# Attended values kept in columns and divided there; three weight subtractions of the first layer moved from VectorE to GpSimd

## The chip, the cores and the metric

One NeuronCore of a Trainium2 chip runs the whole program. The metric is the device time of one launch in microseconds (us). The engines are TensorE (PE, with its weight loads shown as PEld), VectorE (DVE), ScalarE (ACT), GpSimd (POOL) and SyncE (SP), which here only issues DMAs. Each has its own instruction stream; they meet through semaphores.

## What is computed

The input x is 625 tokens of 512 numbers. After a layer norm it goes through two branches that are added up: two layers of a linear-attention transformer ("mix"), and one graph layer with edge softmax ("gnn"). A mixture-of-experts feed-forward layer follows. The change touches only the attention of the two mix layers:

```python
qp = softmax_kernel(q, proj[i], True)      # 625 x 256 features per head, 8 heads of 64
kp = softmax_kernel(k, proj[i], False)
k_sum = kp.sum(axis=2)
d_inv = 1.0 / jnp.einsum('bhnm,bhm->bhn', qp, k_sum)
ctx = jnp.einsum('bhnm,bhnd->bhmd', kp, v)
o = jnp.einsum('bhmd,bhnm,bhn->bhnd', ctx, qp, d_inv)
x = x + o @ Wo[i] + bo[i]
y = layernorm(x, ln2_g[i], ln2_b[i])
h = jax.nn.gelu(y @ W1[i] + b1[i], approximate=False)
x = x + h @ W2[i] + b2[i]
```

## The kernel before

**Whole program.** The loop over `L` runs the three layers one after the other: L = 0 and 1 are the mix layers, L = 2 the graph layer. Tokens are held either in rows (five tiles of 125 tokens on the partitions) or in columns (512 features as four blocks `k` of 128 partitions, 625 tokens along). A projection needs its left side in columns. Each large product is made of three products of fp32r parts: high times high, high times low, low times high. The low part of a weight chunk is `W - WHIGH`, a subtraction over 128x2048 elements (`low_part`, line 1545, on VectorE; chunk 0 is subtracted by GpSimd, line 1044). The low part of activations is made the same way (`low_columns`, line 1539).

**The head loop of a mix layer** goes over eight heads `h`. The order in every engine is the order of the code; there is no scheduler. TensorE per head: `context` (line 567) multiplies key features and values into 65 rows, 64 values and one row with the sum of the features. `context_turned` (line 574) transposes that to 128x65 twice. `attend` (line 585) multiplies it with the query features, which gives the 64 attended values and the denominator as 65 rows by 625 tokens, in two pieces `c` of 375 and 250 tokens. `attended_turned` (line 593) turns these back to rows, five transposes. Around that stand `queries_turned` (line 639) and the feature products of the next pair of heads (`features`, line 559).

VectorE per head: copies `CTXT` (line 1739) and `CTX` (line 1743) out of PSUM, three copies of turned queries (line 1724), for each pair of heads the maxima of the query features (`q_max`, line 1683) and the bias `NQ` that ScalarE's exponentials wait for (line 1689), the additions to two heads' key features (`key_features`, line 1728), and `take_o`: a reciprocal of 125x5 denominators (line 1717) and a product over 125x320 (line 1718). In odd heads 1, 3 and 5 it ends with a `low_part` of chunk 3, 4 or 5.

ScalarE per head: two copies of the attended values out of PSUM (line 1303, the only reader of those banks), exponentials of query features (line 1283) and key features (line 1290).

**Behind the loop** the attended values, now in rows, are transposed again into columns under the tag `oT` (line 466), copied out of PSUM, split in high and low parts (`from_column_form`, `low_columns`), and only then the product with Wo can start (`rows_product`, line 480, one tile of 125 tokens after the other, 12 matmuls each). VectorE adds each tile to the residual (line 1861), takes its statistics and normalizes it for the next transposes (`y2`).

**GpSimd's queue** in layer 0: the DMAs that fill tables with zeros, a `partition_all_reduce` (line 1067), and then the scatter of edge values, which waits for work of layer 0's feed-forward part.

PSUM has eight banks in two rings of four: RA is drained by ScalarE, RV by VectorE. A job takes the next bank of its ring, and TensorE waits until the job four places earlier is drained.

Of the kernel before, what the change touches and what calls it, by code (L numbers as in the profile page):

```python
# [30 lines left out]
ALU = mybir.AluOpType  # L31
# [75 lines left out]
def gps_layer(nc, A, out):  # L107
    ctx = ExitStack()
    with ctx:
# [43 lines left out]
        CTX = sb("CTX", [128, 2, 2, DH + 1])  # L153
# [21 lines left out]
        REC = sb("REC", [P, 2, T])  # L175
# [26 lines left out]
        OCOL = YTFREE[0:DH + 1, 0:2 * N].rearrange("p (s n) -> p s n", s=2)  # L202
# [11 lines left out]
        O = Z  # L214
# [52 lines left out]

        w_high, w_low, col_high, col_low = sem("w_high"), sem("w_low"), sem("col_high"), sem("col_low")
# [137 lines left out]
        def col_form(tag, L):  # L406

            return 3 * L + (("y1", "y2") if L == GNN else ("y1", "oT", "y2")).index(tag)
# [5 lines left out]
        def z_of(tag, L):  # L414
            return ZG if (tag, L) == ("y2", GNN) else Z
# [19 lines left out]
        def _(pe):  # L435
# [21 lines left out]
            def transposes(tag, L, src, c):  # L457

                t0, t1 = FORMS[c]
                if tag != "oT":  # L460
                    wait(z_ready, z_count(tag, L, t1))
# [12 lines left out]
            def rows_product(job, chunk, t, high=YHIGH, low=YLOW):  # L474

                b = bank_for(RV, job)
                w = chunk % WSLOTS
                for k in range(KD):
# [3 lines left out]
                ins.then_inc(RV.filled, 1)  # L482
# [37 lines left out]
            for L in range(LAYERS):  # L520
# [27 lines left out]
                if L != GNN:  # L548
# [40 lines left out]
                    def attended_turned(h):  # L589
                        ready(RA, ("ocol", L, h, 1))  # L590
                        b = bank_for(RV, ("o", L, h))
                        for t in range(T):
                            ins = pe.transpose(b[0:P, t * (DH + 1):(t + 1) * (DH + 1)], OCOL[:, h % 2, t * P:(t + 1) * P],
                                               ident[0:DH + 1, 0:DH + 1])
                        ins.then_inc(vec_filled, 1)
# [52 lines left out]
                    for h in range(H):  # L648
# [3 lines left out]
                        if h % 2 == 0:  # L652
                            if h:
                                attended_turned(h - 1)
# [7 lines left out]
                        else:  # L662
# [3 lines left out]
                            attended_turned(h - 1)  # L666
# [4 lines left out]
                    attended_turned(H - 1)  # L671
                    ready(RV, ("o", L, H - 1))
# [1487 lines left out]
```

## Time and profile before

| | |
|---|---|
| median of 3 runs | 1121.58 us (1120.95 to 1121.82) |
| the profiled execution | 1122.31 us, its span 1120.3 us |
| TensorE busy | 1006.6 us (90% of the span) |
| VectorE busy | 683.2 us (61%) |
| ScalarE busy | 542.0 us (48%) |
| GpSimd busy | 279.3 us (25%) |

The span is from the first to the last instruction on the core; the device time of that execution lies 2.0 us above it. Busy shares are means over stages with different limits, so the head loop and its end have to be read by themselves.

### The profile page before, as it was taken

Reading aid. Unit: us, or ns where it says so; the run is one execution under the profiler, and the core shown is the slowest. Engines: PE = TensorE matmul, PEld = TensorE weight load, DVE = VectorE, ACT = ScalarE, POOL = GpSimd, SP = SyncE. Lnnn points to the kernel's source line nnn. Section 1 sums busy time; section 2 is a strip of 40 time slices with the busy share of each in tenths; the row PEclk is TensorE's granted clock in tenths of the full one; section 3 lists DMA queues with packets and bytes.
Section 4 is the critical chain, followed back from the end, with each engine's and each line's share of the span. In section 5 each row is a group of like instructions: output and inputs, shape, how many; then the busy total and the mean of one; then the engine's idle time right before and its main releaser. Section 6 shows DMA issues by size and latency. Waiting matters only on the chain.

```text
span 1120.3 us, 15881 instructions
## 1 busy us (share of the span) xinstructions
PE 1006.6 (90%) x5995; PEld 751.4 (67%) x5995; DVE 683.2 (61%) x1282; ACT 542.0 (48%) x917; POOL 279.3 (25%) x237
## 2 busy tenths in 40 slices
PE   2889879799999999899999988989999898999893
PEld 2866557788878665588889866768888643444341
DVE  7766767767774678573445489958444772444344
ACT  2466534433425664263333479846332223666561
POOL 6102100044433445544441134310000050000004
PEclk9999999899999999999999999989999999999897
DMA  8995401132233121123336546122420786679925
GB/s 248 240 242 185 162 1 38 38 78 49 69 86 96 2 39 3 2 61 81 77 79 154 149 127 160 41 67 76 147 75 1 287 285 200 213 241 371 334 90 166
DMA packets 97627, 141.69 MB, mean 126 GB/s; under 512 B 47524, under 2 KB 47646, under 8 KB 96928
## 3 DMA queue, kind: packets, MB, share of 16 engines
q1 hardware_dynamic: 38942, 84.03, 22.0%
q0 software_dynamic: 49568, 40.52, 16.6%
q10 hardware_dynamic: 9042, 16.13, 4.6%
q8 instruction: 49, 0.80, 0.3%
q14 instruction: 26, 0.21, 0.1%
HBM read 111.58 MB, written 28.88 MB: 125 GB/s over the span
## 4 chain that ended last, share of the span: by engine, by line
PE 67%; DVE 15%; ACT 7%; issue 6%; DMA 2%; POOL 2%; ACTq 1%; SPq 1%; POOLq 0%; DVEq 0%
PE bank L491 20%; PE bank L780 14%; PE bank L480 6%; PE bank L893 5%; PE bank L559 2%; PE bank L907 2%; PE bank L684 2%; PE bank L585 2%; PE bank L696 2%; PE bank L708 2%; PE bank L818 2%; DMA EWS<-in_L_ffn_expert_w_dram 2%; DVE WLOW L1545 1%; PE bank L639 1%; ACT EXPB L1283 1%
## 5 line engine op out<-in xcount | busy, mean ns | idle before, releaser
L1074 POOL DMA_INDIRECT pair_table<-ATTRS,idx x80 | 168.0, 2100 | 303.1 <-DMA pair_table<-ATTRS,idx 201.9
L491 PE MATMUL bank<-YHIGH,WHIGH 128*128 128x314 f32 (+1 forms) x576 | 181.2, 315 | 12.3 <-DVE YLOW L1539 5.3
L491 PE MATMUL bank<-YHIGH,WLOW 128*128 128x314 f32 (+1 forms) x576 | 178.0, 309 | 0.0
L491 PE MATMUL bank<-YLOW,WHIGH 128*128 128x314 f32 (+1 forms) x576 | 178.0, 309 | 0.0
L491 PEld LDWEIGHTS bank<-YHIGH,WHIGH 128*128 128x128 f32 x576 | 110.6, 192 | 16.4 <-issue 11.4
L491 PEld LDWEIGHTS bank<-YLOW,WHIGH 128*128 128x128 f32 x576 | 110.3, 191 | 0.2
L491 PEld LDWEIGHTS bank<-YHIGH,WLOW 128*128 128x128 f32 x576 | 110.2, 191 | 0.0
L1359 ACT ACTIVATE ARENA<-bank,COLS 128x314 f32<-128x314 f32 (+1 forms) x96 | 49.6, 522 | 119.4 <-PE bank L491 119.3
L893 PE MATMUL bank<-EWS,ZB 128*64 x288 | 100.1, 490 | 3.1 <-issue 1.8
L780 PE MATMUL bank<-WHIGH,HTHIGH 128*125 128x512 f32 x240 | 96.2, 401 | 0.0
L780 PE MATMUL bank<-WHIGH,HTLOW 128*125 128x512 f32 x240 | 95.2, 397 | 0.0
L780 PE MATMUL bank<-WLOW,HTHIGH 128*125 128x512 f32 x240 | 95.2, 397 | 0.0
L1545 DVE TENSOR_TENSOR WLOW<-W,WHIGH 128x2048 fp32r<-128x2048 f32 x35 | 81.2, 2321 | 6.0 <-ACT WHIGH L1199 6.0
L1199 ACT CAST WHIGH<-W 128x2048 fp32r<-128x2048 f32 x36 | 68.2, 1909 | 32.3 <-DMA W<-in_L_mix_W_dram 14.8
L893 PEld LDWEIGHTS bank<-EWS,ZB 128*64 128x64 f32 x288 | 38.0, 137 | 56.2 <-issue 56.2
L895 PE MATMUL bank<-EW1B,ZB 128*64 128x384 f32 x216 | 73.0, 488 | 0.0
L1947 DVE TENSOR_TENSOR HTLOW<-ARENA,HTHIGH 128x625 fp32r<-128x625 f32 x48 | 38.3, 806 | 44.0 <-ACT HTHIGH L1383 44.0
L1922 DVE TENSOR_TENSOR MX<-bank,MX 125x512 f32<-125x512 f32 x40 | 27.4, 689 | 51.1 <-PE bank L780 51.1
L907 PE MATMUL bank<-EWS,PROJ 128*64 x108 | 52.0, 619 | 4.2 <-ACT PROJ L1474 4.2
L780 PEld LDWEIGHTS bank<-WHIGH,HTLOW 128*125 128x125 f32 x240 | 44.8, 187 | 11.6
L780 PEld LDWEIGHTS bank<-WHIGH,HTHIGH 128*125 128x125 f32 x240 | 44.9, 187 | 10.8
L780 PEld LDWEIGHTS bank<-WLOW,HTHIGH 128*125 128x125 f32 x240 | 44.9, 187 | 10.7
(345 smaller groups left out, 2136.8 us busy)
## 6 DMA issues: line engine op xcount, KB each, us to landing
EWS<-in_L_ffn_expert_w_dram SPq DMA_DIRECT2D x16, 1536.0 KB, 12.5
W<-in_L_mix_W_dram SPq DMA_DIRECT2D x16, 1024.0 KB, 5.4
EWS<-in_L_ffn_expert_w_dram SPq DMA_DIRECT2D x16, 768.0 KB, 14.7
pair_table<-zero POOLq DMA_DIRECT2D x5, 2441.4 KB, 45.0
ARENA<-pair_table POOLq DMA_DIRECT2D x5, 2187.5 KB, 11.4
W<-in_L_gnn_W_dram SPq DMA_DIRECT2D x8, 1024.0 KB, 5.3
YT<-turn_rows ACTq DMA_DIRECT2D x34, 194.0 KB, 5.4
slot_in<-zero POOLq DMA_DIRECT2D x18, 256.0 KB, 3.8
```

Of the source, the lines that this page charges most:

```text
L480: ins = pe.matmul(b[0:P, :], X[:, k, t * P:(t + 1) * P], Wp[:, w, k, :], start=(k == 0 and i == 0), stop=(k == KD - 1 and i == 2))
L491: ins = pe.matmul(b[:, 0:n], Wp[:, w, k, m * 128:(m + 1) * 128], X[:, k, n0:n0 + n], start=(k == 0 and i == 0), stop=(k == KD - 1 and i == 2))
L780: ins = pe.matmul(b[0:P, :], X[:, f % 8, t * P:(t + 1) * P], Wp[:, ch % WSLOTS, f % 4, :], start=(f % 4 == 0 and i == 0), stop=(f % 4 == 3 ...
L893: pe.matmul(H_BANK[s][half][0:BLOCK, 0:NI], x_a, EW1[:, bass.ds(slot, 1), k, half * NI:(half + 1) * NI], start=(k == 0), stop=(k == KD - 1))
L895: ins = pe.matmul(H_BANK[s][half][BLOCK:ROWS_TURN, 0:NI], x_b, EW1B[k][:, half * NI:(half + 1) * NI], start=(k == 0), stop=(k == KD - 1))
L907: pe.matmul(O_BANK[0:BLOCK, :], t_a, EW2[:, bass.ds(slot, 1), k, :], start=(k == 0), stop=(k == KI - 1))
L1074: pool.indirect_dma_start(out=pair_table[:, :], out_offset=bass.IndirectOffsetOnAxis(ap=idx[:, j:j + 1], axis=0), in_=VC[:, j, :], in_offs ...
L1199: nc.scalar.copy(WHIGH[:, c % WSLOTS, :, :], weight(c)).then_inc(w_high, 1)
L1359: nc.scalar.activation(HT[:, f % 8, n0 + skip:n0 + n], b[:, skip:n], ACT.Gelu, bias=col("b1", L, f))\
L1545: V.tensor_tensor(WLOW[:, c % WSLOTS, :, :], weight(c), WHIGH[:, c % WSLOTS, :, :].bitcast(F32), ALU.subtract)\
L1922: V.tensor_tensor(dst[:, t, :], b[0:P, :], dst[:, t, :], ALU.add).then_inc(vec_drained, 1)
L1947: V.tensor_tensor(HTLOW[:, f % 8, :], HT[:, f % 8, :], HTHIGH[:, f % 8, :].bitcast(F32), ALU.subtract).then_inc(hid_low, 1)
```

## The change

1. `CTX`, the turned context of a head, becomes 128 columns wide. Even heads put the 64 values in columns 0 to 63 and the denominator's column, repeated 64 times, in 64 to 127; odd heads the other way round. `attend` so gives 128 rows: the 64 attended values on the partitions where the column form wants them, and the denominator 64 times on the other half.
2. ScalarE copies both halves out of PSUM: the denominators to `DENP`, the values to `OT`, which is the column form for the pair of heads k = h // 2 (two copies per piece in place of one).
3. `attended_turned` and `take_o` are gone. Once per pair VectorE takes the reciprocal of 128x625 denominators and multiplies (`ot_part`); ScalarE makes the high part (`ot_high_part`), VectorE the low part (`ot_low_part`). The last pair is done in two pieces of 375 and 250 tokens.
4. The `oT` transposes, copies and splits behind the loop are gone. TensorE begins the first two tiles of the product with Wo with the blocks k = 0, 1, 2 and adds k = 3 when it is there.
5. In layer 0 the low parts of chunks 3, 4 and 5 are made by GpSimd, behind the `partition_all_reduce`. In layer 1 they stay on VectorE.
6. The normalized rows `y2` get another place in SBUF.

The core of the diff:

```diff
+        DENP = YTFREE[:, 0:2 * N].rearrange("p (s n) -> p s n", s=2)
+        CTX = YTFREE[:, 2 * N + 2 * NF:2 * N + 4 * NF].rearrange("p (s m e) -> p s m e", s=2, m=2)
+        OT, OLOW, OHIGH = ZB[:, 0:KD * N].rearrange("p (k n) -> p k n", k=KD), AGGLOW, HTLOW[:, 0:KD, :]
+        OT_PARTS = [(k, 0, N) for k in range(KD - 1)] + [(KD - 1, *columns(c)) for c in range(2)]
...
 # TensorE
-                                ins = pe.matmul(b[0:DH + 1, 0:n1 - n0], CTX[:, h % 2, mh, :], QPT[h % 2][:, mh * N + n0:mh * N + n1],
+                                ins = pe.matmul(b[:, 0:n1 - n0], CTX[:, h % 2, mh, :], QPT[h % 2][:, mh * N + n0:mh * N + n1],
-                            if h:
-                                attended_turned(h - 1)
-                            attended_turned(h - 1)
-                    attended_turned(H - 1)
-                    ready(RV, ("o", L, H - 1))
...
-                    transposes("oT", L, O, 0)
-                    transposes("oT", L, O, 1)
-                    transposes("oT", L, O, 2)
+                    begun = [bank_for(RV, ("x1", L, t)) for t in range(2)]
+                    wait(ot_low, ot_count(L, KD - 1))
+                    for t in range(2):
+                        rows_part(begun[t], c0 + 3, t, range(KD - 1), OHIGH, OLOW)
...
 # GpSimd, behind partition_all_reduce
+            for c in range(3, 6):
+                if c == 3:
+                    pool.wait_ge(w_low, 3)
+                pool.wait_ge(w_high, c + 1)
+                nc.gpsimd.tensor_tensor(WLOW[:, c % WSLOTS, :, :], weight(c), WHIGH[:, c % WSLOTS, :, :].bitcast(F32), ALU.subtract)\
+                    .then_inc(w_low, 1)
...
 # ScalarE
+                    def ot_high_part(i):
+                        k, n0, n1 = OT_PARTS[i]
+                        wait(ot_ready, ot_count(L, i + 1))
+                        nc.scalar.copy(OHIGH[:, k, n0:n1], OT[:, k, n0:n1]).then_inc(ot_high, 1)
...
-                            nc.scalar.copy(OCOL[:, h % 2, n0:n1], b[0:DH + 1, 0:n1 - n0]).then_inc(act_drained, 1)
+                            at, den_at = DH * (h % 2), DH * (1 - h % 2)
+                            nc.scalar.copy(DENP[at:at + DH, h // 2 % 2, n0:n1], b[den_at:den_at + DH, 0:n1 - n0])
+                            nc.scalar.copy(OT[at:at + DH, h // 2, n0:n1], b[at:at + DH, 0:n1 - n0]).then_inc(act_drained, 1)
...
+                        if h % 2 == 0 and h:
+                            ot_high_part(h // 2 - 1)
...
 # VectorE
-                    def take_o(h):
-                        b = fill_of(("o", L, h))
-                        o = b[0:P, 0:T * (DH + 1)].rearrange("p (t e) -> p t e", t=T)
-                        then(V.reciprocal(REC[:, h % 2, :], o[:, :, DH]))
-                        V.tensor_tensor(O[:, :, h * DH:(h + 1) * DH], o[:, :, 0:DH],
-                                        REC[:, h % 2, :].unsqueeze(2).to_broadcast([P, T, DH]), ALU.mult).then_inc(vec_drained, 1)
+                    def ot_part(i):
+                        k, n0, n1 = OT_PARTS[i]
+                        wait(act_drained, RA.count(("ocol", L, 2 * k + 1, 0 if n1 < N else 1)))
+                        then(V.reciprocal(DENP[:, k % 2, n0:n1], DENP[:, k % 2, n0:n1]))
+                        V.tensor_tensor(OT[:, k, n0:n1], OT[:, k, n0:n1], DENP[:, k % 2, n0:n1], ALU.mult).then_inc(ot_ready, 1)
+                    def ot_low_part(i):
+                        k, n0, n1 = OT_PARTS[i]
+                        wait(ot_high, ot_count(L, i + 1))
+                        V.tensor_tensor(OLOW[:, k, n0:n1], OT[:, k, n0:n1], OHIGH[:, k, n0:n1].bitcast(F32), ALU.subtract).then_inc(ot_low, 1)
...
+                            V.tensor_copy(CTX[:, h % 2, :, at:at + DH], turned[:, :, 0:DH])
+                            V.tensor_copy(CTX[:, h % 2, :, den_at:den_at + DH], turned[:, :, DH:DH + 1].to_broadcast([128, 2, DH])).then_inc(vec_drained, 1)
...
                         if h % 2 == 0:
-                            if h:
-                                take_o(h - 1)
                             take_context()
                             for i in range(3):
                                 take_queries(h + 1, i)
+                            if h:
+                                ot_part(h // 2 - 1)
+                            if h + 2 == H:
+                                ot_low_part(0)
+                                ot_low_part(1)
                             if h + 2 < H:
                                 for g in range(2):
                                     q_max(h // 2 + 1, g)
                                     q_bias(h // 2 + 1, 2 * g, 2 * g + 2, 1)
...
-                        if h in (1, 3, 5):
+                        if L and h in (1, 3, 5):
                             low_part(WPER * L + {1: 3, 3: 4, 5: 5}[h])
-                    take_o(H - 1)
+                    ot_low_part(2)
+                    ot_part(3)
+                    ot_part(4)
+                    ot_low_part(3)
+                    ot_low_part(4)
```

Three places in the instruction streams follow, with the line numbers of the kernel they come from. First VectorE in layer 0, from the end of head 1 to the bias that closes head 2's own work, before the change (`YT<-bank` of 65x256 is the copy `CTXT`, `TRB` holds the turned queries, `QM` the maxima, `NQ` the bias):

```order
77 L1545 TENSOR_TENSOR WLOW<-W,WHIGH 128x2048
78 L1739 COPY YT<-bank 65x256
79 L1717 RECIPROCAL REC<-bank 125x5
80 L1718 TENSOR_TENSOR ZB<-bank,REC 125x5x64
81 L1743 COPY CTX<-bank 128x130
82 L1724 TENSOR_SCALAR TRB<-bank 128x500 x2
83 L1724 TENSOR_SCALAR TRB<-bank 128x250
84 L1683 TENSOR_REDUCE QM<-bank 125x2 x2
85 L1689 SCALAR_TENSOR_TENSOR NQ<-QM,DG 125x2x2
```

And in the changed kernel, where `CTX` and the denominators `DENP` lie in the space of YT and `OT` in that of ZB:

```order
77 L1759 COPY YT<-bank 65x256
78 L1765 COPY YT<-bank 128x2x64
79 L1766 COPY YT<-bank 128x2x64
80 L1744 TENSOR_SCALAR TRB<-bank 128x500 x2
81 L1744 TENSOR_SCALAR TRB<-bank 128x250
82 L1733 RECIPROCAL YT<-YT 128x625
83 L1734 TENSOR_TENSOR ZB<-ZB,YT 128x625
84 L1699 TENSOR_REDUCE QM<-bank 125x2 x2
85 L1705 SCALAR_TENSOR_TENSOR NQ<-QM,DG 125x2x2
```

The subtraction and the small reciprocal with its product are gone ahead of the queries' copies, and a reciprocal and a product over 128x625 stand between those copies and the maxima.

Second, VectorE from head 6 to the end of the loop in the changed kernel, layer 0 (`AGGLOW<-ZB,HTLOW` is the low part of `OT`, since OLOW and OHIGH share those spaces):

```order
121 L1733 RECIPROCAL YT<-YT 128x625
122 L1734 TENSOR_TENSOR ZB<-ZB,YT 128x625
123 L1739 TENSOR_TENSOR AGGLOW<-ZB,HTLOW 128x625 x2
124 L1759 COPY YT<-bank 65x256
125 L1765 COPY YT<-bank 128x2x64
126 L1766 COPY YT<-bank 128x2x64
127 L1739 TENSOR_TENSOR AGGLOW<-ZB,HTLOW 128x625
128 L1733 RECIPROCAL YT<-YT 128x375
129 L1734 TENSOR_TENSOR ZB<-ZB,YT 128x375
130 L1733 RECIPROCAL YT<-YT 128x250
131 L1734 TENSOR_TENSOR ZB<-ZB,YT 128x250
132 L1739 TENSOR_TENSOR AGGLOW<-ZB,HTLOW 128x375
```

Ahead of head 7's `CTXT` copy (row 124) now stand one reciprocal, one product and two subtractions over 128x625.

Third, GpSimd's stream in the changed kernel, behind the zero-filling DMAs of layer 0 (an ISA row without names prepares the engine for another kind of instruction):

```order
28 L1065 DMA slot_out<-zero 128x10x512
29 L1068 ISA
30 L1068 ISA emaxa<-emax 125x8
31 L1073 ISA
32 L1073 TENSOR_TENSOR WLOW<-W,WHIGH 128x2048 x3
33 L1081 DMA pair_table<-ATTRS,idx 390753x8 x80
```

Rows 31 and 32 are new; before, the scatter of row 33 followed directly on row 30.

## Rows read from the trace of the kernel before

**Rows 1.** VectorE in time, heads 2 and 3 of layer 0.
```profile
113.67 0.41 DVE L1739 COPY YT<-bank 65x256 f32<-65x256 f32 x1
...
114.63 0.28 DVE L1743 COPY CTX<-bank 128x130 f32<-128x130 f32 x1
114.95 1.59 DVE L1724 TENSOR_SCALAR TRB<-bank 128x500 f32<-128x500 f32 x3
118.75 1.29 DVE L1683 TENSOR_REDUCE QM<-bank 125x2 f32<-125x512 f32 x2 [2.21 <-PE bank L559]
120.08 0.16 DVE L1689 SCALAR_TENSOR_TENSOR NQ<-QM,DG 125x4 f32<-125x4 f32 x1
...
125.12 1.55 DVE L1728 TENSOR_SCALAR ARENA<-ARENA 125x1280 f32<-125x1280 f32 x2
...
128.38 0.82 DVE L1767 TENSOR_TENSOR ATTRS<-ATTRS,emaxa 125x640 f32<-125x640 f32 x1
129.11 2.28 DVE L1545 TENSOR_TENSOR WLOW<-W,WHIGH 128x2048 fp32r<-128x2048 f32 x1
131.31 0.41 DVE L1739 COPY YT<-bank 65x256 f32<-65x256 f32 x1
```

**Rows 2.** TensorE in the same pair: context of head 4, then head 3 turned.
```profile
127.31 2.32 PE L567 MATMUL bank<-ARENA,V 125*65 125x256 f32 x10
129.47 0.66 PE L593 MATMUL bank<-ident,YT 65*125 65x65 f32 x5
```

**Rows 3.** VectorE's context copies of heads 4, 6 and 7 in layer 1.
```profile
432.00 0.41 DVE L1739 COPY YT<-bank 65x256 f32<-65x256 f32 x1
...
448.91 0.41 DVE L1739 COPY YT<-bank 65x256 f32<-65x256 f32 x1
...
455.10 0.42 DVE L1739 COPY YT<-bank 65x256 f32<-65x256 f32 x1 [3.32 <-PE bank L567]
```

**Rows 4.** Both loops' ends: last attend, first Wo product, first residual addition.
```profile
155.61 2.32 PE L585 MATMUL bank<-TRB,CTX 128*65 128x375 f32 x8
...
165.15 0.79 PE L480 MATMUL bank<-WHIGH,YHIGH 128*125 128x512 f32 x1 [2.83 <-DVE YLOW L1539]
...
167.54 0.49 DVE L1851 CAST EXPB<-ATTRS 125x640 bf16<-125x640 f32 x1
...
170.19 0.68 DVE L1861 TENSOR_TENSOR MX<-bank,MX 125x512 f32<-125x512 f32 x1
...
456.30 2.32 PE L585 MATMUL bank<-TRB,CTX 128*65 128x375 f32 x8
...
470.38 0.69 DVE L1861 TENSOR_TENSOR MX<-bank,MX 125x512 f32<-125x512 f32 x1 [2.06 <-PE bank L480]
```

**Rows 5.** Stretch of first Wo products: us, busy (count), clock, DMA share, GB/s.
```profile
165.20:168.60 3.40, 3.40 (x8) 2.71 (x9) 2.69 (x5) 2.15 (x3) 0.00 (x0) 0.51 0.00 0
```

**Rows 6.** VectorE's reciprocals and one tensor_tensor: ns min/median/max.
```profile
L1522 DVE RECIPROCAL rstd<-sd x25: 162/163/166, 172.2 to 876.8; 125x1 f32<-125x1 f32 x25
L1812 DVE RECIPROCAL rden<-rden x20: 165/165/166, 640.1 to 731.4; 125x2 f32<-125x2 f32 x20
L1570 DVE RECIPROCAL rstd<-sd x1: 190/190/190, 10.2 to 10.2; 125x5 f32<-125x5 f32 x1
L1575 DVE TENSOR_TENSOR rstd_z<-rstd_x,rstd x1: 165/165/165, 11.4 to 11.4; 125x5 f32<-125x5 f32 x1
```

**Rows 7.** Groups by line with shapes near the new ones: busy us, mean ns.
```profile
L1947 DVE TENSOR_TENSOR HTLOW<-ARENA,HTHIGH 128x625 fp32r<-128x625 f32 x48 | 38.3, 806 | 44.0 <-ACT HTHIGH L1383 44.0
L1303 ACT COPY YT<-bank 65x375 f32<-65x375 f32 x16 | 7.4, 465 | 38.7 <-PE bank L585 38.7
```

**Rows 8.** GpSimd's subtraction, VectorE beside it, GpSimd's last work before the loop's end.
```profile
13.06 4.80 POOL L1044 TENSOR_TENSOR WLOW<-W,WHIGH 128x2048 fp32r<-128x2048 f32 x1 [9.95 <-ACT WHIGH L1199]
...
L1577 DVE TENSOR_SCALAR ZB<-XN,mv,rstd_z x5: 542/543/4730, 11.6 to 13.4; 125x512 f32<-125x512 f32 x5
...
120.59 0.40 POOL L1067 PARTITION_ALL_REDUCE emaxa<-emax  x1 [6.00 <-issue]
```

More of the change, by code:

```diff
@@ L152, in gps_layer @@
         spare = sb("spare", [P, 1])
-        CTX = sb("CTX", [128, 2, 2, DH + 1])
         ident = sb("ident", [128, 128])
@@ L174, in gps_layer @@
         NQ = sb("NQ", [P, H, T])
-        REC = sb("REC", [P, 2, T])
         EDGEN = placed("EDGEN", [128, 5 * EB])
@@ L406, in col_form, with ot_count @@
         def col_form(tag, L):
-            return 3 * L + (("y1", "y2") if L == GNN else ("y1", "oT", "y2")).index(tag)
+            return 2 * L + ("y1", "y2").index(tag)
+        OT_PARTS = [(k, 0, N) for k in range(KD - 1)] + [(KD - 1, *columns(c)) for c in range(2)]
+        def ot_count(L, parts):
+            return len(OT_PARTS) * L + parts
         Z_ORDER = [("y1", 0), ("y2", 0), ("y1", 1), ("y2", 1), ("y1", 2), ("y2", 2), ("yf", 0)]
@@ L414, in z_of @@
         def z_of(tag, L):
-            return ZG if (tag, L) == ("y2", GNN) else Z
+            return Z if tag != "y2" else ZG if L == GNN else ZA
         def z_count(tag, L, tiles):
@@ L459, in transposes @@
                 t0, t1 = FORMS[c]
-                if tag != "oT":
-                    wait(z_ready, z_count(tag, L, t1))
+                wait(z_ready, z_count(tag, L, t1))
                 for k in range(KD):
@@ L472, in column_form_ready, with rows_part @@
                 wait(col_low, 3 * col_form(tag, L) + 2 + c)
-            def rows_product(job, chunk, t, high=YHIGH, low=YLOW):
-                b = bank_for(RV, job)
+            def rows_part(b, chunk, t, ks, high, low):
                 w = chunk % WSLOTS
-                for k in range(KD):
+                for k in ks:
                     for i, (X, Wp) in enumerate(high_low(high, low, WHIGH, WLOW)):
@@ L481, in rows_product @@
                                         start=(k == 0 and i == 0), stop=(k == KD - 1 and i == 2))
-                ins.then_inc(RV.filled, 1)
+                return ins
+            def rows_product(job, chunk, t, high=YHIGH, low=YLOW):
+                rows_part(bank_for(RV, job), chunk, t, range(KD), high, low).then_inc(RV.filled, 1)
             def columns_product(ring, job, chunk, m, c):
@@ L737, in _ @@
                     if L != GNN:
-                        column_form_ready("oT", L, 0 if t < CHUNKS[0][1] else 1)
-                        rows_product(("x1", L, t), c0 + 3, t)
+                        wait(ot_low, ot_count(L, KD if t < CHUNKS[0][1] else KD + 1))
+                        if t < 2:
+                            rows_part(begun[t], c0 + 3, t, range(KD - 1, KD), OHIGH, OLOW).then_inc(RV.filled, 1)
+                        else:
+                            rows_product(("x1", L, t), c0 + 3, t, OHIGH, OLOW)
                     else:
@@ L1351, in _ @@
                 if L != GNN:
-                    for c in range(3):
-                        from_column_form("oT", L, c)
+                    for c in range(2):
+                        ot_high_part(KD - 1 + c)
                 begin_form("y2", L)
@@ L1756, in _ @@
                             take_context()
-                            take_o(h - 1)
                             if h + 1 < H:
@@ L1842, in _ @@
                                         ALU.subtract).then_inc(agg_low, 1)
-                if L != GNN:
-                    for c in range(3):
-                        from_column_form("oT", L, c)
-                        low_columns("oT", L, c)
                 dve.wait_ge(vec_step, resid_step)
@@ L1934, in _ @@
                     for c in {2: (6,), 8: (8,), 10: (9,), 12: (10,), 14: (11,)}.get(f, ()):
+                        wait(w_low, WPER * L + c)
                         low_part(WPER * L + c)
```

14 lines of the change are left out of this document (4 added, 10 removed).

## The prediction

> **What bounds the kernel now.** I read the groups by line, then VectorE and TensorE in order of time through the head loops, then the ends of both loops, and last every reciprocal and every GpSimd instruction.
>
> In the loop no engine is full; the engines hand work round. A pair of heads takes 16.91 us (from one even head's context copy to the next, 432.00 to 448.91 [rows 3]); in layer 0 the pair of heads 2 and 3 takes 17.64 [rows 1], as the edge subtraction stands in it too. The reader is to see two things in [rows 1]. From 116.54 to 118.75 VectorE waits 2.21 us for TensorE's features: the only real hole in an even head. And behind the copies of head 3 come the edge subtraction and the weight subtraction, until 131.31, while TensorE had the context of head 4 ready at 129.63 and only `attended_turned` (0.66) to do after it [rows 2]. So the subtraction of 2.28 us is partly on the path: about 1 us per pair.
>
> At the end of the loop attend is done at 157.93 and the first product with Wo starts at 165.15; the first residual addition comes 12.26 us after attend in layer 0 and, with 458.62 and 470.38, 11.76 in layer 1 [rows 4]. The first products also run at the lower of TensorE's two clocks (1.2 GHz): 0.51 of full speed was granted after that pause [rows 5].
>
> **The change, part by part.**
>
> *The division.* Per layer it needs reciprocals of 128x625 three times, of 128x375 once and of 128x250 once. The trace has none wider than five elements, and those rows carry the forecast [rows 6]: 163 ns for one element, 165 for two, 190 for five, while another instruction over five takes 165. From two to five that is 8.3 ns an element, from one to five 6.75; at VectorE's ordinary rate three more elements would add about 3 ns (128x625 takes 806 ns for a subtraction, with its fixed part 1.3 ns an element [rows 7]). Bounds for 128x625: below 0.81 us, if a reciprocal streams like the subtraction; above 0.15 + 625 x 0.0083 = 5.4 us. I take 7.5 ns an element, the middle of the two slopes: 4.85 us for 625, 2.95 for 375, 2.05 for 250. The Trainium skill (VectorE: DVE Perf Modes, section "Walkthrough: the 8-slice pipeline in each mode") says that the reciprocal is an iterative divide with a repeat count of 8. Read as eight cycles for an element, with the 1.04 ns that a column takes, that gives an estimate of 5.4 us for 625 and would add 0.5 us to each of the eight reciprocals' worth of work (three and one in two pieces, in two layers), 4 us in all. The slopes of the trace speak for it.
>
> *An even head from 2 on*, with 0 at its `CTXT` copy. Without `take_o` the CTX copies start at about 0.85 (0.96 before); now two, together 0.55 (0.28 each [rows 1], overlapped): 1.4. Queries 1.59: 3.0. Reciprocal 4.85, product 0.80: 8.6. Only 2.2 us of this fits the hole. Maxima and bias (1.29 and 0.16): 10.1. Before, the bias was there at 6.6. Everything of the odd head waits for that bias: ScalarE's exponentials, the banks that they free, `context_turned`, attend, the queries and the next context, in this order.
>
> *From the bias to the next even head.* Before: from 120.24 to the end of head 4's context at 129.63, 9.4 us [rows 1, 2]. The turning of a head (0.66, its tail overlapped: 0.6) goes, but attend must now wait for two context copies; I leave 9.1. Layer 0: 10.1 + 9.1 = 19.2. In layer 1 VectorE ends its queries 8.1 us after the bias (120.24 to 128.38), less 0.4 for `take_o` (0.67) against the extra copy (0.25), and its weight subtraction adds 2.2: 10.1 + 7.8 + 2.2 = 20.1.
>
> *The pairs.* The first pair (heads 0, 1) has no reciprocal: it gains 1.3 in layer 0 (the subtraction and a turning leave) and 0.4 in layer 1. The second: layer 0, 19.2 against 17.64 = +1.6; layer 1, 20.1 against 16.91 = +3.2. The third: +2.3 and +3.2. Head 6 to head 7's copy took 6.19 (448.91 to 455.10 [rows 3]); now 3.0 + 4.85 + 0.80 + two low parts of 0.80 = 10.2: +4.0 in each layer.
>
> *The end.* From attend's end: ScalarE copies a piece twice (0.47 for 375 tokens [rows 7]), the first piece is there at once. Reciprocal 2.95, product 0.55, reciprocal 2.05, product 0.4, low part of the first piece 0.55: 6.7. TensorE meanwhile does 18 of the 24 matmuls of two tiles (eight take 3.40 us at the half clock [rows 5], so some 0.22 each at the full one, 4 us), waits, and adds three (0.7) with the pipeline's tail. The residual addition can start at 7.6: layer 1 gains 11.76 - 7.6 = 4.1. In layer 0 VectorE first does its low part and four edge instructions (2.65 us before, from 167.54 to 170.19 [rows 4]): 9.8, a gain of 2.5. The slow clock of [rows 5] goes with the pause and is in these sums.
>
> *GpSimd's three subtractions* take 4.80 us each. They start behind the reduction at 120.99; the order shows another preparing row ahead of them, and the one before the reduction cost 6.00 [rows 8], so between 121 and 127, for 14.4 us. They are needed only behind the loop: no wait. But [rows 8] also shows what runs beside: a VectorE instruction of 543 ns, issued at 13.4 inside GpSimd's 13.06 to 17.86, took 4730 ns. It stood still until GpSimd was done: 4.2 us. In the loop the key additions (SBUF to SBUF, like that one), the edge subtraction and the new product fall in this time. Bounds: nothing, or three hits on the path, 10 us. I take one, 4.2. The Trainium skill (SBUF — State Buffer, section "Who interferes with whom") says that such a pair takes an exclusive lock for a whole instruction, and that a VectorE instruction with two SBUF inputs is held too; the trace agrees with the lock for one input.
>
> *Costed at nothing:* ScalarE's four copies a head and the high parts lie in its waits for the bias; if they did not, each head's banks would come one copy of each piece, 0.8 us, later. Attend with 128 output rows moves the same columns. The edge scatter and the other queues keep their order.
>
> **The sum.** Layer 0: -1.3 + 1.6 + 2.3 + 4.0 - 2.5 = +4.1, with GpSimd +8.3. Layer 1: -0.4 + 3.2 + 3.2 + 4.0 - 4.1 = +5.9. Together +14.2 on the profiled 1122.31, which is 1136.5; that execution lies 0.7 above the median of 1121.58, so 1135.8. I say 1135. With 6.75 ns (4.4 us for 625) and no hit: +14.2 - 3.8 - 4.2 = +6, 1128; with 8.3 ns and two hits: +14.2 + 4.2 + 4.2 = +22.6, 1144. A measurement of this kernel tells 0.2% (2.2 us) from no change.
>
> **Rivals.**
>
> *A fast reciprocal*, 0.81 us for 625. Then reciprocal and product (1.6) fit the hole of 2.21. Pairs: layer 0 -1.3, -2.0, -1.4, layer 1 -0.4 each; head 6: +0.2 each. End: addition 5.7 and 5.05 after attend, -6.6 and -6.7. Sum -11.1 - 7.7 = -18.8, with one hit -14.6: 1103 to 1113, about 1107. It wins as soon as the reciprocal of 625 takes less than 3.1 us (14.2 us over eight such reciprocals' worth is 1.8 less than 4.85). For it: nothing but the small size of the rows compared. Against it: 25 ns for three elements in a width where nothing else grows. Chance 0.17. The Trainium skill (Vector Engine (DVE) Microarchitecture Reference, section "Measured stream behaviour on trn2") gives built-in operations one column a cycle, which would be this case.
>
> *GpSimd never on the path, reciprocal of 4.4 us*: 1128; and below it, to 1124, if the waits overlap better than I laid them end to end. For it: VectorE may win the port back between two subtractions. Chance 0.18.
>
> *All three subtractions hit*, with a slow reciprocal: layer 0 loses up to 10 more, 1142 to 1148. Three of VectorE's kinds of work in that time are exposed. Chance 0.12.
>
> *The forecast*, 1129 to 1142: 0.53. It takes in the middle of both unknowns.
>
> **Chances and range.** Faster by over 0.2%: 0.18. Within 0.2%: 0.05, from the edge between the first two rivals. Slower: 0.77. The range 1114 to 1146 leaves out the heart of the fast case and a little above. The likeliest case alone: 1129 to 1142.
>
> **What would show it.** Reciprocal rows of 128x625 near 4.9 us; a pair near 19 us in layer 0 and 20 in layer 1; VectorE without its 2.21 us hole and TensorE waiting 3 us and more for banks behind the exponentials; key additions or the edge subtraction of some 4 to 5 us in layer 0; partial Wo products right behind attend and a pause of 2 to 3 us before the last block. A reciprocal row near 0.8 us would turn the sign.

## The result, and the profile after

| | before | changed |
|---|---|---|
| median of the first comparison | 1121.7 us (4 runs) | 1138.8 us (4 runs), ratio 1.0147 [1.0123, 1.017] |
| median of the second (below) | 1122.67 us (17 runs) | 1141.46 us (6 runs), ratio 1.0172 [1.0142, 1.0203] |
| profiled execution | 1122.31 us, span 1120.3 | 1135.68 us, span 1133.9 |

The change makes the kernel slower by 1.5 to 1.7%. The profiled execution is the lowest of its four, so its trace shows 13.6 us of span where the medians show 17.

The page of the changed kernel: busy time of each engine, and the chain that ended last. TensorE's busy time is as before; VectorE has 26 us more, and its share of the chain is 18%, where it was 15%; the reciprocals' line alone has 3%.

```profile
PE 1004.0 (89%) x5875; PEld 750.8 (66%) x5875; DVE 708.8 (63%) x1275; ACT 554.0 (49%) x929; POOL 296.2 (26%) x240
...
PE 62%; DVE 18%; ACT 6%; issue 6%; DMA 4%; POOL 2%; SPq 1%; ACTq 1%; POOLq 0%; DVEq 0%
```

VectorE's groups by line and form. The reciprocal of 128x625 takes 4.05 us, five times the product over the same tile. In [rows 6] no reciprocal was wider than five elements.

```profile
L1733 DVE RECIPROCAL YT<-YT 128x625 f32<-128x625 f32 x6 | 24.3, 4054 | 0.0
L1733 DVE RECIPROCAL YT<-YT 128x375 f32<-128x375 f32 x2 | 5.0, 2501 | 6.4 <-ACT ZB L1317 6.4
L1733 DVE RECIPROCAL YT<-YT 128x250 f32<-128x250 f32 x2 | 3.4, 1708 | 0.0
L1734 DVE TENSOR_TENSOR ZB<-ZB,YT 128x625 f32<-128x625 f32 x6 | 4.9, 810 | 0.2
```

VectorE in time, heads 2 and 3 of layer 0, to be laid beside [rows 1]. The hole of 2.21 us behind the queries' copies is gone: the reciprocal stands there, and the biases of the next pair come 2.5 us later for it. Then a new wait of 3.13 us, for TensorE, and the edge subtraction, 0.82 us in [rows 1], takes 4.68. The stretch from head 2's to head 4's context copy grew from 17.64 to 24.24 us. (Brackets at a row's end hold the wait ahead of it and what ended that wait.)

```profile
113.83 0.42 DVE L1759 COPY YT<-bank 65x256 f32<-65x256 f32 x1 [1.21 <-PE bank L576]
...
116.62 4.05 DVE L1733 RECIPROCAL YT<-YT 128x625 f32<-128x625 f32 x1
...
122.75 0.17 DVE L1705 SCALAR_TENSOR_TENSOR NQ<-QM,DG 125x4 f32<-125x4 f32 x1
...
127.06 1.56 DVE L1748 TENSOR_SCALAR ARENA<-ARENA 125x1280 f32<-125x1280 f32 x2
131.75 1.81 DVE L1744 TENSOR_SCALAR TRB<-bank 128x500 f32<-128x500 f32 x3 [3.13 <-PE bank L640]
133.47 4.68 DVE L1792 TENSOR_TENSOR ATTRS<-ATTRS,emaxa 125x640 f32<-125x640 f32 x1
138.07 0.41 DVE L1759 COPY YT<-bank 65x256 f32<-65x256 f32 x1
```

GpSimd beside it. Its three subtractions run from 128.16 to 142.52, 4.8 us each, so the second ends near 137.7: the edge subtraction stood until then. The copies of turned queries at 131.75 and those of head 5 at 139.35 also run beside them and take 1.8 us for 1.59.

```profile
119.87 0.39 POOL L1068 PARTITION_ALL_REDUCE emaxa<-emax  x1 [6.18 <-issue]
128.16 14.36 POOL L1073 TENSOR_TENSOR WLOW<-W,WHIGH 128x2048 fp32r<-128x2048 f32 x3 [7.90 <-issue]
```

VectorE's marks in layer 1, for [rows 3, 4]: context copies of heads 2, 4, 6 and 7, and the first residual addition. A pair takes 20.5 us where it took 16.9, head 6 takes 9.04 where it took 6.19; from head 7's copy to the addition it is 12.15 where it was 15.28. The end of the loop gives back a part.

```profile
423.96 0.41 DVE L1759 COPY YT<-bank 65x256 f32<-65x256 f32 x1
...
444.51 0.41 DVE L1759 COPY YT<-bank 65x256 f32<-65x256 f32 x1
...
465.02 0.41 DVE L1759 COPY YT<-bank 65x256 f32<-65x256 f32 x1
...
474.06 0.41 DVE L1759 COPY YT<-bank 65x256 f32<-65x256 f32 x1
...
486.21 0.69 DVE L1886 TENSOR_TENSOR MX<-bank,MX 125x512 f32<-125x512 f32 x1 [0.70 <-PE bank L485]
```

TensorE ahead of the attended product of head 3 in layer 1, and that product. Behind a pause of 2.44 us for the exponentials, 1.04 us of work and another 0.58 us, the eight matmuls take 3.91 us; those of the even heads of this layer take 2.27. Head 7's take 4.54. In the kernel before, all sixteen attended products took 2.27 or 2.32 us ([rows 4] show two of them).

```profile
434.88 0.70 PE L568 MATMUL bank<-PROJ,QK 64*125 64x256 f32 x4 [2.44 <-ACT EXPB L1290]
435.51 0.34 PE L583 MATMUL bank<-ident,YT 65*128 65x65 f32 x2
436.43 3.91 PE L594 MATMUL bank<-TRB,YT 128*128 128x375 f32 x8 [0.58 <-DVE YT L1766]
...
474.52 0.48 PE L583 MATMUL bank<-ident,YT 65*128 65x65 f32 x2 [3.36 <-DVE YT L1759]
475.58 4.54 PE L594 MATMUL bank<-TRB,YT 128*128 128x375 f32 x8 [0.58 <-DVE YT L1766]
```

The same stretches as windows; the granted clock is the third number from the end. 0.50 is the lower of the two levels, 1.2 GHz, for the whole of head 7's product; in head 3's it came back on the way.

```profile
436.40:440.30 3.90, 3.87 (x10) 2.53 (x11) 2.53 (x5) 2.37 (x5) 2.02 (x2) 0.59 0.11 2
...
474.00:479.50 5.50, 4.39 (x10) 2.81 (x11) 1.71 (x6) 0.93 (x2) 3.29 (x2) 0.50 0.08 1
```

### The profile page after: what moved, and what is told of

It reads as the page before. It is cut to its first block, busy times and chain, and to the rows that moved or that the text cites. A ratio compares the mean times of both kernels' runs of the same rounds, so it can differ in the third digit from the quotient of the medians.

```text
span 1133.9 us, 15655 instructions
## 1 busy us (share of the span) xinstructions
PE 1004.0 (89%) x5875; PEld 750.8 (66%) x5875; DVE 708.8 (63%) x1275; ACT 554.0 (49%) x929; POOL 296.2 (26%) x240
## 4 chain that ended last, share of the span: by engine, by line
PE 62%; DVE 18%; ACT 6%; issue 6%; DMA 4%; POOL 2%; SPq 1%; ACTq 1%; POOLq 0%; DVEq 0%
PE bank L500 18%; PE bank L781 14%; PE bank L894 5%; PE bank L485 4%; DVE YT L1733 3%; PE bank L594 3%; PE bank L908 2%; PE bank L568 2%; PE bank L680 2%; PE bank L692 2%; PE bank L819 2%; DMA W<-in_L_gnn_Wo_dram 2%; PE bank L704 1%; DMA EWS<-in_L_ffn_expert_w_dram 1%; DVE TRB L1744 1%
## 5 line engine op out<-in xcount | busy, mean ns | idle before, releaser
L1561 DVE TENSOR_TENSOR WLOW<-W,WHIGH 128x2048 fp32r<-128x2048 f32 x32 | 74.4, 2324 | 6.3 <-ACT WHIGH L1206 6.3
L568 PE MATMUL bank<-PROJ,QK 64*125 64x256 f32 x320 | 44.7, 398 | 14.6 <-ACT EXPB L1290 7.9
## 6 DMA issues: line engine op xcount, KB each, us to landing
EWS<-in_L_ffn_expert_w_dram SPq DMA_DIRECT2D x16, 768.0 KB, 13.6
```

Of the source, the lines that this page charges most:

```text
L568: ins = pe.matmul(two[e][0:P, m0:m0 + NF], x[r0:r0 + DH, hp, t * P:(t + 1) * P], PROJ[r0:r0 + DH, L % 2, e, :], start=True, stop=True)
L1561: V.tensor_tensor(WLOW[:, c % WSLOTS, :, :], weight(c), WHIGH[:, c % WSLOTS, :, :].bitcast(F32), ALU.subtract)\
```

## The experiments

My theory after this trace: the reciprocals are the loss, as time on VectorE's chain and through the pauses that put TensorE on half clock; GpSimd's move is about a wash. The rivals: the doubled copies and GpSimd's subtractions are the loss and the reciprocal mostly fills a wait; or GpSimd's move is most of it; or it is a gain.

The table has each kernel's head loops in its profiled execution, from head 0's context copy to the first residual addition. It is the quickest way to see where a kernel won. The last three kernels were measured in a third comparison, on another chip, where the kernel before took 1122.39 us (21 runs). One trace of a loop is good to some 1.4 us only: layer 1 is the same in before, pool_only and pool_quarters, and took 72.26, 70.85 and 73.30 us, with all of the difference behind head 7's context copy.

| kernel | time us | ratio to before | loop L0 | loop L1 |
|---|---|---|---|---|
| before | 1122.4 to 1122.7 | 1 | 73.43 | 72.26 |
| changed, first / again | 1138.8 / 1141.46 | 1.0147 / 1.0172 | 81.13 / 86.11 | 78.75 / 78.85 |
| no_reciprocal | 1114.72 | 0.992 [0.989, 0.995] | 71.85 | 64.51 |
| low_on_vector | 1137.69 | 1.0144 [1.0118, 1.0169] | 81.11 | 78.91 |
| pool_only | 1126.88 | 1.004 [1.0015, 1.0066] | 79.44 | 70.85 |
| pool_quarters | 1122.18 | 0.9991 [0.9971, 1.001] | 74.39 | 73.30 |
| context_twice | 1129.0 | 1.0064 [1.0041, 1.0088] | 78.06 | 74.24 |
| inverse_on_scalar | 1110.44 | 0.9888 [0.9857, 0.9918] | 66.46 | 64.85 |

**after_again: the changed kernel again.**

> The changed kernel once more, beside the kernel before, to have the size of the loss again on the chip on which the next three run. Both theories expect the same of it: 1136 to 1140 us, a ratio of 1.012 to 1.017. In its trace the reciprocal of 128x625 takes 4.05 us, the edge subtraction of head 3 takes over 4 us beside GpSimd's three subtractions, and the attended products of heads 3 and 7 of the first layer and 3, 5 and 7 of the second layer take 3.9 to 4.5 us for 8 records where the other heads take 2.3.

1141.46 us, 1137.9 to 1147.88, a little above what was expected. The attended products named are slow again, 3.9 to 4.5 us, and head 5's of the first layer too. The trace has something that the first did not. VectorE in time, heads 2 and 3 of layer 0:

```profile
125.99 3.73 DVE L1705 SCALAR_TENSOR_TENSOR NQ<-QM,DG 125x4 f32<-125x4 f32 x1
...
131.81 2.38 DVE L1705 SCALAR_TENSOR_TENSOR NQ<-QM,DG 125x2 f32<-125x2 f32 x1
134.12 5.96 DVE L1748 TENSOR_SCALAR ARENA<-ARENA 125x1280 f32<-125x1280 f32 x2
...
141.50 0.81 DVE L1792 TENSOR_TENSOR ATTRS<-ATTRS,emaxa 125x640 f32<-125x640 f32 x1
```

A bias over four elements takes 3.73 us in place of 0.17, the next one 2.38, the key additions 5.96 in place of 1.56, and the edge subtraction, which I had expected above 4, runs in its usual 0.81. GpSimd's subtractions ran from 125.21 here, 9.5 us behind head 2's copy, where the first execution had them 14.3 us behind it. Two biases and the key additions are held in place of one edge subtraction, and the stretch is 27.79 us where the first had 24.24. This trace is that of the slowest of six executions, the first that of the fastest of four. In no_reciprocal and pool_only below GpSimd starts 6.9 and 7.2 us behind head 2's copy, and the same instructions are held. So the loss by GpSimd seems to depend on when it starts, which no run sets on purpose, and the first profile was a lucky one.

**no_reciprocal.** Leaves out the division: a comparison of the tile with itself, which writes 1.0, stands in the reciprocal's place, with the same shape and waits.

```diff
-then(V.reciprocal(DENP[:, k % 2, n0:n1], DENP[:, k % 2, n0:n1]))
+then(V.tensor_tensor(DENP[:, k % 2, n0:n1], DENP[:, k % 2, n0:n1], DENP[:, k % 2, n0:n1], ALU.is_equal))
```

> Each reciprocal of the denominators (128x625 and the two pieces of the last pair, in both layers) is replaced by a comparison of the same tile with itself, which writes 1.0: the division is left out of the computation, the instruction with its place, shape and waits stays. Theory A (the reciprocal's 6.3 ns per element is what the change loses by, twice: as time on VectorE's chain and as pauses of TensorE behind which its clock is at half): the substitute takes about 0.8 us for 625, each of the six long ones is 3.2 us shorter, the pauses ahead of the attended products of heads 3, 5 and 7 fall to 1 us or less and these run in 2.3 us in place of 3.9 to 4.5; 6 x 3.2 + 2 x 2 for the last pieces = 23 us less on VectorE, of which at least 4 in each layer turn into waits for TensorE: 1138 - 15 to 20 = 1118 to 1123, so at or a little below the kernel before. Theory B (the loss is the copies doubled in the head stations and GpSimd's subtractions, the reciprocal mostly fills a wait): not more than 8 us less, 1130 or more.

26.7 us less than the changed kernel, more than either theory said, and 8 us below the kernel before. VectorE in layer 1, from head 2 to head 4: a pair takes 16.49, and no attended product is longer than 2.38 us.

```profile
418.39 0.41 DVE L1759 COPY YT<-bank 65x256 f32<-65x256 f32 x1
...
421.17 0.80 DVE L1733 TENSOR_TENSOR YT<-YT 128x625 f32<-128x625 f32 x1
422.00 0.81 DVE L1734 TENSOR_TENSOR ZB<-ZB,YT 128x625 f32<-128x625 f32 x1
423.47 1.29 DVE L1699 TENSOR_REDUCE QM<-bank 125x2 f32<-125x512 f32 x2 [0.65 <-PE bank L568]
...
434.88 0.41 DVE L1759 COPY YT<-bank 65x256 f32<-65x256 f32 x1
```

The reciprocals are 13.0 us a layer longer than their substitutes (three times 3.25, and with the products' durations for the small substitutes once 1.95 and once 1.3), and the loops are 14.3 us shorter in each layer (the table, against the run again). I had taken off 4 us a layer for waits. What was left out of that, it seems, is the clock: in the run again three attended products of each layer took 3.9 to 4.5 us, here none does. The rival with the reciprocal hidden falls. Layer 0 still has the held instructions: 25.15 us from head 2 to head 4 where the next pair takes 15.60.

**low_on_vector and pool_only: the two halves of the change apart.** low_on_vector is the changed kernel with this; pool_only is the kernel before with the opposite.

```diff
-            for c in range(3, 6):
-                if c == 3:
-                    pool.wait_ge(w_low, 3)
-                pool.wait_ge(w_high, c + 1)
-                nc.gpsimd.tensor_tensor(WLOW[:, c % WSLOTS, :, :], weight(c), WHIGH[:, c % WSLOTS, :, :].bitcast(F32), ALU.subtract)\
-                    .then_inc(w_low, 1)
...
-                        if L and h in (1, 3, 5):
+                        if h in (1, 3, 5):
```

> The changed kernel with GpSimd's three subtractions of the first layer back on VectorE, behind heads 1, 3 and 5, as the kernel before has them and as the second layer has them still. Theory A (a wash): the edge subtraction of head 3 takes 0.8 us in place of 4.7 and the copies beside it lose their 0.2 us (-4.2), and the three low parts of about 1 us stand in the odd stations again (+3): the first layer's stretches from the context copy of head 2 to that of head 4 fall from 24.2 to about 20.5 us as in the second layer, the next one goes from 18.4 to 20.5; in all 1138 - 2 to + 1. Theory B (the subtractions on GpSimd are what the change gains by, and the loss is elsewhere): 1141 or more. Theory C (GpSimd's subtractions are most of the loss): 1130 or less.

> The kernel before with only the second edit: GpSimd subtracts the low parts of the first layer's chunks 3, 4 and 5, VectorE no longer does. Theory A: three times 1 us less on VectorE's chain in the first layer, and one instruction on tiles in SBUF that meets GpSimd's subtractions and takes about 4 us longer: 1121.7 + 0 to 2. Theory B (GpSimd's subtractions never stand on the path): 1121.7 - 2 to 3, 1119. Theory C (each of the three holds up a VectorE instruction): +8 or more, 1130.

The columns alone cost 15 us, GpSimd's subtractions alone 4.2 (1.7 to 7.4 by the interval). On the columns, the change is 3.8 us slower with GpSimd than without it, in the same comparison, but the two intervals of the table overlap, and the changed kernel's first ratio, 1.0147, is no different from 1.0144. So moving them is shown to lose on the kernel before, and on the columns it is no gain and a wash at best. In low_on_vector no instruction is held; its stretches are 22.7 and 19.0, not two of 20.5. VectorE in pool_only, heads 2 and 3 of layer 0, and then GpSimd:

```profile
122.01 3.89 DVE L1695 SCALAR_TENSOR_TENSOR NQ<-QM,DG 125x4 f32<-125x4 f32 x1
...
129.27 1.09 DVE L1695 SCALAR_TENSOR_TENSOR NQ<-QM,DG 125x2 f32<-125x2 f32 x1
130.29 5.96 DVE L1734 TENSOR_SCALAR ARENA<-ARENA 125x1280 f32<-125x1280 f32 x2
```

```profile
121.39 13.44 POOL L1072 TENSOR_TENSOR WLOW<-W,WHIGH 128x2048 fp32r<-128x2048 f32 x3 [8.22 <-issue]
```

Three subtractions of 4.48 us end at 125.87, 130.35 and 134.83. The first bias ends at 125.90, the second at 130.36, and the first key addition, begun at 130.29, can have run only behind 134.83. Both held biases end with a GpSimd instruction. Head 2 to head 4 takes 25.46 us in place of 16.9 to 17.6, the two other pairs gain 0.9 each. A part of that price is again TensorE's clock: head 3's attended product, behind a pause of 2.98 us, takes 4.38 us for 2.32, with 0.50 granted from 127.6 to 131.9.

```profile
127.61 4.38 PE L585 MATMUL bank<-TRB,CTX 128*65 128x375 f32 x8
```

The twelve executions lie between 1121.26 and 1135.33 and those of the kernel before within 8.1 us, so the price seems to differ from one to the next; only one of them has a trace.

**pool_quarters.** pool_only with each subtraction in four.

```diff
-                nc.gpsimd.tensor_tensor(WLOW[:, c % WSLOTS, :, :], weight(c), WHIGH[:, c % WSLOTS, :, :].bitcast(F32), ALU.subtract)\
-                    .then_inc(w_low, 1)
+                for k in range(KD):
+                    ins = nc.gpsimd.tensor_tensor(WLOW[:, c % WSLOTS, k, :], weight(c)[:, k, :], WHIGH[:, c % WSLOTS, k, :].bitcast(F32),
+                                                  ALU.subtract)
+                ins.then_inc(w_low, 1)
```

> The kernel of pool_only (the kernel before, with GpSimd's subtractions alone) with each subtraction of 128x2048 cut into four of 128x512, so 12 instructions of some 1.1 to 1.2 us in place of 3 of 4.48. Theory A (a VectorE instruction whose operands all lie in SBUF stands until the GpSimd instruction that runs has ended): no VectorE instruction is held longer than 1.2 us, the bias additions of 4 elements that took 3.7 and 2.4 take under 1.4, the key additions 1 to 2 us each in place of 3; the stretch from head 2 to head 4 falls from 25.5 to 20 to 22 us and the time to that of the kernel before, 1119 to 1124. Theory B (the hold is a matter of GpSimd's total work in that stretch, as a share of a port): the same VectorE instructions are slowed by the same sum, 8 us, the time stays 3 to 5 us above the kernel before.

VectorE in the same stretch, and then GpSimd:

```profile
124.11 1.10 DVE L1697 SCALAR_TENSOR_TENSOR NQ<-QM,DG 125x2 f32<-125x2 f32 x1
125.13 3.79 DVE L1736 TENSOR_SCALAR ARENA<-ARENA 125x1280 f32<-125x1280 f32 x2
...
130.34 1.61 DVE L1775 TENSOR_TENSOR ATTRS<-ATTRS,emaxa 125x640 f32<-125x640 f32 x1
```

```profile
123.93 16.50 POOL L1073 TENSOR_TENSOR WLOW<-W,WHIGH 128x512 fp32r<-128x512 f32 x12 [7.05 <-issue]
```

GpSimd needs 3 us more in all, and 1.38 us for each of the 12; no VectorE instruction is held longer than about 1.2. The stretch is 19.13 (a little under the forecast), the time that of the kernel before, and the executions lie within 7.8 us in place of 14. The two traces are not alike in everything: GpSimd starts 11.2 us behind head 2's copy here and 7.2 in pool_only, so both biases over four elements were done before it, and the shorter stretch owes something to that. The length of each hold doesn't: none outlasts a GpSimd instruction of 1.38 us, where the key additions alone lost 4.4 us in pool_only. The hold goes by the length of one instruction and not by GpSimd's total, which grew. That is the lock of the Trainium skill (SBUF — State Buffer, section "Who interferes with whom"): whoever issues first has the shared ports for a whole instruction. Its list of who asks for them agrees in the main: the instructions with two SBUF inputs and the key additions are held, while maxima (0.74 us here and there) and, from 141.10 to 145.15 in the first trace, a reciprocal beside GpSimd's last 1.4 us keep their time. The copies of queries out of PSUM lose 0.2 us in the first trace (1.8 for 1.59); they are not held, but no run shows what that is.

**context_twice.** low_on_vector with more work for TensorE in its pause. The diff is against low_on_vector. The context stays the same, as the first matmul of each round starts the sum anew.

```diff
-                        for t in range(T):
-                            ins = pe.matmul(b[0:DH + 1, 0:NF], V1[:, t, h, :], KP[:, h, t, :], start=(t == 0), stop=(t == T - 1))
+                        for again in range(2 if h in (3, 5, 7) else 1):
+                            for t in range(T):
+                                ins = pe.matmul(b[0:DH + 1, 0:NF], V1[:, t, h, :], KP[:, h, t, :], start=(t == 0), stop=(t == T - 1))
```

> The kernel of low_on_vector in which TensorE does the context products of heads 3, 5 and 7 twice, into the same bank (2.3 us more of them, the result is the same), so that most of its pause ahead of those heads' attended products is filled with work. Theory A (the pause halves the clock for what follows): in the second layer the attended products of heads 3, 5 and 7 take 2.4 us in place of 4.0, 3.9 and 4.5, and each stretch between even heads is shorter by up to 1.6 us, 19.0 to 19.5 in place of 20.6; in all 5 to 10 us less than low_on_vector. Theory B (the half clock comes from something else, or the doubled work delays the head more than the clock gives back): stretches of 20.6 or longer, no gain or a loss.

TensorE in layer 1 around head 3, and then the window of its attended product:

```profile
425.78 4.05 PE L577 MATMUL bank<-ARENA,V 125*65 125x256 f32 x18
430.11 0.70 PE L568 MATMUL bank<-PROJ,QK 64*125 64x256 f32 x4 [0.28 <-ACT EXPB L1285]
430.75 0.34 PE L584 MATMUL bank<-ident,YT 65*128 65x65 f32 x2
431.67 2.37 PE L595 MATMUL bank<-TRB,YT 128*128 128x375 f32 x8 [0.58 <-DVE YT L1761]
```

```profile
431.60:434.10 2.50, 2.43 (x11) 1.79 (x12) 2.47 (x6) 1.51 (x4) 1.23 (x1) 1.00 0.17 3
```

The doubled products took 1.7 us more (4.05 for 2.37). More work, and 8.7 us less than low_on_vector (0.8% by the ratios, which were taken in two comparisons). The clock stays at 1.00, the product takes 2.37 us, the pairs take 19.01 in place of 20.6 and the end 10.67 in place of 12.15: 4.7 us in layer 1 and 3.1 in layer 0 (the table), which had been lost to the half clock. The pause is filled and the wait behind it is the same as before, so it is the pause, and not the matmul's new 128 rows, that slows it. The same trace has the counterpart: head 4's product in layer 0, behind a wait of 2.15 us for VectorE that nothing fills, takes 3.96 us at a granted clock of 0.56, in this kernel as in low_on_vector. The length of the last pause alone doesn't tell, though: in no_reciprocal head 3's product of layer 0 came behind 2.20 and 0.58 us of waiting and ran in 2.37 us at 1.00.

**inverse_on_scalar.** low_on_vector, the reciprocal moved to ScalarE. What VectorE lost, ScalarE does in its waits. The diff leaves out the loads of ScalarE's function tables, which are placed by hand.

```diff
-                            nc.scalar.copy(DENP[at:at + DH, h // 2 % 2, n0:n1], b[den_at:den_at + DH, 0:n1 - n0])
+                            nc.scalar.activation(DENP[at:at + DH, h // 2 % 2, n0:n1], b[den_at:den_at + DH, 0:n1 - n0], ACT.Ln).then_inc(ln_done, 1)
...
+                            for i, (k, p0, p1) in enumerate(OT_PARTS):
+                                if h == 2 * k + 1 and p1 == n1:
+                                    wait(ln_done, 2 * H * L + 2 * h + c + 1)
+                                    nc.scalar.activation(DENP[:, k % 2, p0:p1], DENP[:, k % 2, p0:p1], ACT.Exp, scale=-1.0).then_inc(inv_ready, 1)
...
-                        then(V.reciprocal(DENP[:, k % 2, n0:n1], DENP[:, k % 2, n0:n1]))
+                        wait(inv_ready, ot_count(L, i + 1))
```

> The kernel of low_on_vector in which the reciprocal leaves VectorE: ScalarE takes the denominators out of the bank through Ln in place of the copy (0.28 us either way), and turns the pair of heads into its inverse by one Exp of minus that, 128x625 (some 0.6 us); VectorE only multiplies. The tables of ScalarE are loaded by hand at the places of before, with one set for both functions. Theory A (the reciprocal's 4.05 us on VectorE's chain is the whole loss of the columns, and GpSimd's subtractions are a loss of their own): the stretches between the even heads' context copies fall from 20.6 to at most 16.5 us, as where the reciprocal was left out, all attended products take 2.3 us, and the first layer has no held VectorE instruction: 1114.7 (the run without reciprocals) - 8.5 (its held instructions) + 2.7 (low parts) = about 1109, below the kernel before by 10 us or more. Theory B (ScalarE becomes late instead: its Exp stands ahead of the exponentials of the queries and delays them): stretches of 17.5 or more, 1120 or more.

VectorE in layer 1, from head 2 to head 4, and then ScalarE (the denominators' Ln, the inverse of the pair):

```profile
423.76 0.41 DVE L1768 COPY YT<-bank 65x256 f32<-65x256 f32 x1
...
426.54 0.80 DVE L1743 TENSOR_TENSOR ZB<-ZB,YT 128x625 f32<-128x625 f32 x1
428.84 1.29 DVE L1708 TENSOR_REDUCE QM<-bank 125x2 f32<-125x512 f32 x2 [1.50 <-PE bank L569]
...
440.31 0.41 DVE L1768 COPY YT<-bank 65x256 f32<-65x256 f32 x1
```

```profile
426.94 0.48 ACT L1315 ACTIVATE YT<-bank 64x375 f32<-64x375 f32 x1 [0.87 <-PE bank L595]
...
437.91 0.73 ACT L1320 ACTIVATE YT<-YT 128x625 f32<-128x625 f32 x1
443.49 0.48 ACT L1315 ACTIVATE YT<-bank 64x375 f32<-64x375 f32 x1 [4.85 <-PE bank L595]
```

1110.44 us against 1109 expected, 12 us below the kernel before and faster than both kernels. The hole behind the queries is there again (1.50), the Exp of 0.73 us lies ahead of a wait of 4.85, the pair takes 16.55, and no attended product takes over 2.37 us. The idea of the columns was a good one; only the place of its division was not. The Ln costs what the copy had (0.48 us for 375).

## Why the prediction was right, and where it was not

The direction, the place and nearly the size held: 1135 forecast, 1138.8 measured, inside the likeliest case of 1129 to 1142. But terms that erred in opposite ways stand behind the sum, so that its closeness is partly luck.

- *The reciprocal* was mis-sized: 4.85 us taken, 4.05 measured, 2.50 for 2.95 and 1.71 for 2.05. From (4054 - 1708) / 375 it is 6.26 ns an element, below both slopes of [rows 6] between which I chose. The Trainium skill (VectorE: DVE Perf Modes, section "Walkthrough: the 8-slice pipeline in each mode") gives a repeat count of 8, from which I had an estimate of 5.4 us; the rows don't bear out that reading. The turning point of 3.1 us is not contradicted, but it is only bracketed: at 4.05 us the kernel is slower, with the substitute of 0.80 us it is faster (1114.7; that rival's 1103 to 1113 allowed for one hit, and there were several). A straight line between these two runs, 26.7 us for 3.25, would put it near 1.8 us; that is an estimate, and no run lies in between.
- *The half clock of the attended products* was left out. "Attend with 128 output rows moves the same columns" is true, but I costed it at full clock behind pauses that I had forecast myself; I counted the clock only at the end of the loop [rows 5]. It costs 4.7 us in layer 1 and 3.1 in layer 0, by what context_twice gained net of its added work. It hides in the right-looking numbers: the pair in layer 1 was forecast at 20.1 and took 20.5, but at full clock it takes 19.0.
- *The end of the loop.* Forecast 7.6 us from attend to the first addition in layer 1; it took 6.1 (480.12 to 486.21), since pieces and products overlap better than I laid them. Head 7's product at half clock (+2.2) took more than that back: a gain of 3.1 from head 7's copy where 4.1 was forecast for the stretch behind attend. TensorE's pause before the last block was 1.45 us in layer 0 and 0.56 in layer 1, where I had said 2 to 3.
- *GpSimd: "I take one, 4.2"* is the step that failed in kind. One was held in the first trace, by 3.9 us, and it was the edge subtraction, as the list said. But in the three other traces that have these subtractions whole, two biases and the key additions are held, and the stretch is 8.0 to 9.6 us longer than the next pair's in the same trace (27.79 for 19.79, 25.46 for 16.01, 25.15 for 15.60), where the first trace has 5.9 (24.24 for 18.35); 0.7 of each is the edge subtraction's own time. The start was mis-sized too: 121 to 127 forecast, 128.16 in the first trace, behind 7.90 us in place of 6.00. The list of exposed work lacked the biases: they read 2 or 4 elements and seemed nothing, but all exponentials wait for them. The rival "all three subtractions hit" was thus the case in three of four traces, at a chance of 0.12, though the whole move cost only 4.2 us at the median where it was made alone; its 1142 to 1148 is where the changed kernel's two longest executions lie (1146.75, 1147.88).
- *The first pair* gained 1.30 and 0.48 for 1.3 and 0.4; head 6 lost 2.85 in each layer for 4.0, of which the reciprocal explains 0.8.
- *Sums of layers*: layer 0 +8.3 forecast, +7.7 in the first trace and +12.7 in the second; layer 1 +5.9 forecast, +6.5 and +6.6. Outside the loops the first trace has 1.5 us ahead of them and 2.2 back behind; none of the edits lies there, and their cause stays open.

## What to carry to other kernels

Price an elementwise instruction by its own kind: over 625 elements a reciprocal took 4.05 us where a product took 0.81, and moving a division from five columns for each head to 625 for each pair turned 0.4 us into 4. Where VectorE gates the exponentials that gate TensorE, such an instruction costs its length and then the clock behind the pause. Before handing work to GpSimd, look at which small instructions of VectorE read SBUF in that time and at who waits for them; cut the work into short instructions, or leave it.

## What the runs showed of the hardware that was not expected

- VectorE's reciprocal takes 6.26 ns an element with 0.14 us fixed (1.71, 2.50 and 4.05 us for 250, 375 and 625).
- TensorE fell to half clock in the middle of a busy loop, behind a pause of 2.44 us, 1.04 us of work and 0.58 us; with the pause at 0.28 us it stayed at full clock. Once, in no_reciprocal, it kept the full clock behind 2.20 and 0.58 us. Giving it 1.7 us of useless work in three heads of each layer made the kernel 8.7 us faster than low_on_vector.
- A VectorE instruction of four elements took 3.7 us beside a GpSimd subtraction, 0.17 without it, while maxima beside it kept their time and copies from PSUM lost 0.2 us at most.
- Between the reduction over partitions and its first subtraction GpSimd shows 6.85 to 8.22 us in five traces in which it waited for nothing that the profile shows; before the reduction it was 5.7 to 6.9. Nothing tried here explains it.
- ScalarE made the inverse of 128x625 as Exp of minus Ln in 0.73 us on top of what the copy cost.
